# Values as the stationary operand in the attention product, softmax sums divided out at the sum over heads, and new ranks for the planner's lanes

### What is the reference?

```python
q = (h @ wq).reshape(b, s, H, HD)          # H = 16 heads, HD = 128
k = (h @ wk).reshape(b, s, H, HD)
v = (h @ wv).reshape(b, s, H, HD)
scores = jnp.einsum('bqhd,bkhd->bhqk', q, k) / np.sqrt(HD)
scores = jnp.where(causal, scores, -1e9)
attn = jax.nn.softmax(scores, axis=-1)
ao = jnp.einsum('bhqk,bkhd->bqhd', attn, v).reshape(b, s, H * HD) @ wo
x = x + ao
h = rmsnorm(x, ln2_w)                      # then router, experts, out = x + routed + shared
```

### What was edited?

Four things, in one edit:

1. `apply` swaps the operands: the values of a key block are stationary, the transposed probabilities of all query blocks that see it move (256 columns, 128 for the last key block of a chunk). The result comes out with the head's channels in partitions, so `even_out`, the PE part of `turn_out` and the tile `ao` go; ACT's copy to `aoT` reads the product's bank (`move_out`).
2. The softmax sum is no longer divided out there. `project_out` runs per head (two matmuls of 256 columns, one per query block), and DVE adds each head's result, scaled by the inverse sum, to the residual: two SCALAR_TENSOR_TENSOR of 128x256 per head in place of one TENSOR_TENSOR of 128x512 per four heads.
3. Buffers: three `aoT` (before four), four `hh` (before three), three `cw_rows` (before two).
4. All ranks, `EARLIER` and the PE estimate have new values, which gives every engine a new order.

```diff
-CW = 2
+CW = 3
...
-WO_GROUP = 4
+AOTS, HIDDENS = 3, 4
...
-    return "pe", sum(0.025 + 0.0019 * n for n in columns)
+    return "pe", sum(0.018 + 0.00172 * n for n in columns)
...
-        return [Lane(self.fetches(), 1.0, 1), Lane(self.decays(), 0.9), Lane(self.drives()), Lane(self.scans()),
+        return [Lane(self.fetches(), 1.30, 1), Lane(self.decays(), 0.80), Lane(self.drives(), 0.70), Lane(self.scans(), -0.10),
...
-EARLIER = {"pe": 0.0, "dve": 0.4, "act": 0.0, "pool": 1.0, "sp": 1.0}
+EARLIER = {'pe': 0.1, 'dve': 0.2, 'act': 0.7, 'pool': 1.0, 'sp': 1.0}
...
 # Tensor.apply
-                    for qb in queries_of(c, kb):
-                        at = i * SIZES[c] + qb * P
-                        mm = self.matmul(b[:, qb * HEAD:(qb + 1) * HEAD], moving[:, at:at + P],
-                                         tile[:, 1, kb * HEAD:(kb + 1) * HEAD], start=kb == 0 and qb == 0,
-                                         stop=kb == START[c] // P + qb, skip_group_check=True)
+                    seen = queries_of(c, kb)
+                    lo, hi = seen[0] * P, SIZES[c]
+                    mm = self.matmul(b[:, lo:hi], tile[:, 1, kb * HEAD:(kb + 1) * HEAD],
+                                     moving[:, i * hi + lo:(i + 1) * hi], start=kb == 0, stop=kb == last,
+                                     skip_group_check=True)
...
 # Tensor.project_out, now per head
+                e.wait_ge(aot_ready, c, h)
+                b = self.take(("wo", c, h), x4_ready, c, h)
                 for tb in range(blocks(c)):
+                    mm = self.matmul(b[:, tb * DIM:(tb + 1) * DIM], aot[head(c, h) % len(aot)][:, tb * P:(tb + 1) * P],
+                                     w_o[:, h, :], start=True, stop=True)
...
 # Scalar: even_out goes, turn_out becomes
+            def move_out(self, c, h):
+                e, g = self.e, head(c, h)
                 e.wait_value(av_mm, turns(c, h, key_groups(c) - 1))
+                e.wait_ge(wo_mm, *divmod(g - len(aot), HEADS))
+                self.activation(aot[g % len(aot)][:, 0:SIZES[c]], bank_of("ao", c, h)[:, 0:SIZES[c]],
                                 ACT.Copy).then_inc(aot_ready.sem, 1)
...
 # Vector.project_out
+                e.wait_ge(wo_mm, c, h)
+                e.wait_ge(inverted, c, h)
+                if h:
+                    e.wait_ge(x4_ready, c, h - 1)
...
+                for tb in range(blocks(c)):
+                    done = self.stt(x4[:, tb, :], b[:, tb * DIM:(tb + 1) * DIM], st[:, 2, tb:tb + 1], x[:, tb, :],
+                                    ALU.mult, ALU.add)
```

More of the change, by code:

```diff
@@ L402, in lanes @@
     def lanes(self):
-        return [Lane(self.first(), 1.0, 8), Lane(self.second(), 1.5, 16)]
+        return [Lane(self.first(), 0.80, 8), Lane(self.second(), 1.40, 16)]
     def softplus(self, c, g, given, use):
@@ L523, in lanes @@
     def lanes(self):
[L524 to L528, removed]
+        return [Lane(self.into_heads(), 1.20, 8), Lane(self.projections(), 0.60, 8), Lane(self.scores(), 0.90, 6),
+                Lane(self.products(), 1.00, 8), Lane(self.results(), 0.80, 8), Lane(self.experts(), 0.90, 2),
+                Lane(self.routing(), 1.00, 8), Lane(self.weights(), 1.30, 2),
+                Lane(self.hidden(), 1.00, 6),
+                Lane(self.weighed(), 1.10, 4), Lane(self.sums(), 1.40, 6)]
     def rms(self, c, r, given):
@@ L668, in routing @@
         for c in range(CHUNKS):
-            n, size, last = blocks(c), SIZES[c], ("x4", c, HEADS // WO_GROUP - 1)
+            n, size, last = blocks(c), SIZES[c], ("x4", c, HEADS - 1)
             yield from self.rms(c, 1, last)
@@ L738, in weave @@
     units = Units(p, reached)
-    lanes = [*Chain(p).lanes(), Lane(load_lane(p), 0.5), Lane(chore_lane(p), 0.5), *units.lanes(), *Attention(p).lanes()]
+    lanes = [*Chain(p).lanes(), Lane(load_lane(p), -0.90), Lane(chore_lane(p), 1.40), *units.lanes(), *Attention(p).lanes()]
     def places(stage):
@@ L1572, in apply @@
-                mm.then_inc(av_mm, 1)
-            def turn_out(self, c, h):
-                self.e.wait_ge(ao_ready, c, h)
-                b = self.take(("out", c, h), aot_ready, c, h)
-                self.turned(b, [(tb * P, ao[h % 2][:, tb, :]) for tb in range(blocks(c))]).then_inc(out_mm.sem, 1)
-            def project_out(self, c, g):
+                    seen = queries_of(c, kb)
[3 more added lines that the diff above has]
+                                     skip_group_check=True)
@@ L1580, in project_out @@
+                mm.then_inc(av_mm, 1)
+            def project_out(self, c, h):
                 e = self.e
-                e.wait_ge(aot_ready, c, (g + 1) * WO_GROUP - 1)
+                e.wait_ge(aot_ready, c, h)
                 e.wait_value(moe_in, MOE_IN)
-                b = self.take(("wo", c, g), x4_ready, c, g)
-                heads = range(g * WO_GROUP, (g + 1) * WO_GROUP)
+                b = self.take(("wo", c, h), x4_ready, c, h)
                 for tb in range(blocks(c)):
-                    mm = self.project(b[:, tb * DIM:(tb + 1) * DIM],
-                                      [aot[head(c, h) % len(aot)][:, tb * P:(tb + 1) * P] for h in heads],
-                                      [w_o[:, h, :] for h in heads])
+                    mm = self.matmul(b[:, tb * DIM:(tb + 1) * DIM], aot[head(c, h) % len(aot)][:, tb * P:(tb + 1) * P],
+                                     w_o[:, h, :], start=True, stop=True)
```

79 lines of the change are left out of this document (26 added, 53 removed).

### Where does the old version spend its time?

One profiled execution on the slowest core, in us unless ns is written; L12 is line 12 of the kernel. 1 busy time (PEld: TensorE's weight loads), 2 busy tenths in 40 slices (PEclk: granted clock), 3 DMA queues, 4 the chain that ended last, 5 costly groups with the idle time before them and its releaser, 6 DMA issues. The chain is left out here.

```text
span 1455.5 us, 18332 instructions
## 1 busy us (share of the span) xinstructions
PE 1155.7 (79%) x5864; PEld 912.0 (63%) x5864; DVE 1002.3 (69%) x1787; ACT 627.3 (43%) x1667; POOL 576.4 (40%) x471
## 2 busy tenths in 40 slices
PE   4557246684884889779989788899988989999797
PEld 2335123563773677557767576678867867787676
DVE  6888999889988879999985899633334333333333
ACT  5445545455664333577743543334432113433210
POOL 2566466764796557469950288300000000000000
PEclk9788779897897999979999899899999999999999
DMA  4752134432554555346631367333331642222154
GB/s 134 246 181 67 51 115 137 120 104 79 159 167 148 165 174 163 111 136 193 213 108 62 100 214 242 120 100 101 124 119 55 202 149 74 98 98 88 54 168 125
DMA packets 105440, 191.63 MB, mean 132 GB/s; under 512 B 11648, under 2 KB 42368, under 8 KB 105088
## 3 DMA queue, kind: packets, MB, share of 16 engines
q1 hardware_dynamic: 91520, 177.42, 39.1%
q10 hardware_dynamic: 13824, 13.05, 2.7%
HBM read 176.33 MB, written 14.09 MB: 131 GB/s over the span
## 5 line engine op out<-in xcount | busy, mean ns | idle before, releaser
L1953 DVE TENSOR_TENSOR_SCAN scan_banks<-scan_banks,h_end,drive 128x256 f32<-128x256 f32 x512 | 359.5, 744 | 15.2 <-ACT scan_banks L1680 8.3
L2301 POOL TENSOR_TENSOR sum<-sum,state 128x512 f32<-128x512 f32 x174 | 225.8, 1298 | 79.7 <-DVE state L1963 79.3
L2304 POOL TENSOR_TENSOR stats_b<-stats_b,neg_half 128x2 f32<-128x2 f32 x12 | 8.4, 702 | 521.7 <-DVE stats_b L2123 344.8
L2280 POOL TENSOR_TENSOR drive<-w0T,bc_rows 128x512 f32<-128x512 f32 x128 | 163.9, 1282 | 126.3 <-DVE scan_banks L1953 60.1
L2280 POOL TENSOR_TENSOR drive<-w1T,bc_rows 128x512 f32<-128x512 f32 x128 | 163.7, 1280 | 102.1 <-DVE scan_banks L1953 37.2
L2138 DVE TENSOR_REDUCE soft<-score_banks 128x1 f32<-128x128 f32 (+7 forms) x128 | 95.8, 753 | 132.8 <-PE score_banks L1546 132.5
L1544 PE MATMUL score_banks<-kv,qT 128*128 128x512 f32 (+3 forms) x384 | 155.4, 521 | 27.7 <-ACT probs L1842 25.0
L1963 DVE TENSOR_TENSOR state<-scan_banks,bc_rows 128x512 f32<-128x512 f32 x256 | 174.1, 680 | 0.1
L1394 PE MATMUL score_banks<-state,ident 128*128 128x256 f32 x256 | 84.6, 467 | 79.7 <-DVE state L1963 79.4
L1842 ACT ACTIVATE probs<-score_banks,soft 128x128 f32<-128x128 f32 (+7 forms) x128 | 94.8, 741 | 104.0 <-DVE soft L2138 103.9
L1680 ACT ACTIVATE scan_banks<-delta1T,a 128x256 f32<-128x256 f32 x256 | 111.9, 472 | 48.5 <-DVE state L1963 43.8
(11 more groups left out here) (206 smaller groups left out, 2108.4 us busy)
## 6 DMA issues: line engine op xcount, KB each, us to landing
bc_rows<-bc_rows SPq DMA_DIRECT2D x256, 256.0 KB, 3.6
streamed_w<-in_w_head SPq DMA_DIRECT2D x64, 384.0 KB, 5.0
expert_w<-in_w_moe SPq DMA_DIRECT2D x52, 384.0 KB, 5.2
kv_past<-kv ACTq DMA_DIRECT2D x48, 256.0 KB, 3.9
kv<-in_w_moe SPq DMA_DIRECT2D x32, 384.0 KB, 4.2
kv<-kv_past SPq DMA_DIRECT2D x16, 768.0 KB, 4.7
kv<-kv_past SPq DMA_DIRECT2D x16, 512.0 KB, 4.8
streamed_w<-in_w_moe SPq DMA_DIRECT2D x16, 384.0 KB, 4.7
```

Of the source, the lines that this page charges most:

```text
L1953: done = e.engine.tensor_tensor_scan(states, states, drive[g % len(drive)][:, i, 0:size], h_end[layer][:, n, kt:kt + 1], ALU.mult, ALU.add)
L2280: self.tt(drive[g % len(drive)][:, :, 0:size], w_of(layer, c)[:, PAIR * half:PAIR * (half + 1), 0:size], rows_of(g, c, 0), ALU.mult).then_ ...
L2301: self.tt(to, so_far, slot_of(c, layer, k), ALU.add).then_inc(added, 1)
```

### How fast was the old version?

| | |
|---|---|
| median of 3 runs (lowest to highest) | 1447.67 us (1444.29 to 1453.71) |
| profiled execution, its own time | 1456.77 us |
| its span, first to last instruction | 1455.5 us |
| busy: PE, DVE, ACT, POOL | 1155.7, 1002.3, 627.3, 576.4 us |
| mean granted TensorE clock | 0.926 of full speed |

### What happened to the run time?

Change in run time: -4.0%.

The changed kernel takes 1390.63 us (median of 4 runs, 1388.01 to 1393.36) against 1447.68 us before: a ratio of 0.960 with a 95% interval of 0.956 to 0.964. The forecast was 1391. The sum behind it holds in its large lines and not in all of its terms, and one premise of it, that DVE alone sets the first phase, did not stand up to the runs: at the end of that phase PE sets the pace. The mean granted TensorE clock is 0.933 of full speed in the profiled execution, 0.926 in the one before; that doesn't make the difference, since an execution of the kernel before at 0.933 (beside `fill_v8`) took 1444.67 us.

A forecast was written before the change was run, and what follows sets the result against it. DVE was taken to bound phase 1 and PE phase 2: 884.6 + 105 = 990 us, and 527.9 - 109 - 6 - 4 = 409. Span 1399, execution 1400, less 9.1 gives 1391 us; range over the cases 1355 to 1438.

The forecast's parts named there:

- Heads moved: Attention of chunk 2 moved ahead of the last weighing: 10.5 heads at 10.4 us each, phase 2 loses 109 us.
- DVE's work in the first phase: Up to the last weighing, additions, maxima, inverses and copies add 72.4 us, giving 884.6 us of DVE work.
- Idle time, 105: DVE's idle time up to the last weighing: 115.4 us before, taken as 105 since experts partly fill a hole.
- DVE sets it: Phase 1, up to the last weighing, is set by DVE (88% busy before), making it 990 us.
- Values stationary: Attention products in phase 2, 256 columns wide: 0.09 us saved per chunk-3 head; with transposes gone, -6 us in all.
- 0.32 per head: PE saving per head in phase 2 from wider products and dropped ao transposes; -6 us for 18.5 heads.
- Second phase: Behind the last weighing, set by PE: 527.9 - 109 - 6 - 4 = 409 us.
- From the profiled execution to the median: Whole kernel: span 1399, execution 1400, less the 9.1 us the earlier execution lay above its median, gives 1391 us.
- Saturation by share: Rival for phase 1: DVE's idle time grows with its work, 12.4% of the phase as before; 1411 us, chance 0.18.
- No overlap in the tail: Rival for the last 12.5 heads of phase 1: 15 us each, 56 us more; 1447 us, chance 0.09.
- Additions stop the scans: Rival for phase 1: 44 heads' additions each wait 1.65 us for PE, scans behind; +73 us, 1464 us, chance 0.07.
- Wide products cheap: Rival for attention products: half a 128-column product's cost is fixed, so 256 columns cost 0.334 us; 1379 us, chance 0.06.

The follow-up runs named there:

- fill_v8: Changed kernel with chunk 3's PE order rearranged around a head's two scores, third transpose group's copy on DVE, fourth's on ACT; 1378.53 us, ratio 0.952.
- narrow: Changed kernel with each 256-column attention product with the values cut into two of 128 columns, same order; 1393.33 us, ratio 0.961.
- alg_only: New attention product and per-head addition with the ranks, EARLIER, PE estimate and hh and cw_rows buffers of the kernel before; 1440.48 us, ratio 0.994.
- pe_early: Changed kernel with PE making each head's product with w_o twice in the three earlier chunks; 1423.95 us, ratio 0.983.

### Why was the prediction right, and where it was not?

- *Heads moved.* 10.6 heads by the order, as put. Their worth in the second phase was mis-sized: -109 forecast, -123 by the landmarks. Part of the difference is the product with `w_o`: before, it came for four heads at once, 3.7 us with its drain, and the first such group of chunk 2 stood behind the last scan (its addition is at 956.90 us) though three of its four heads had their softmax sums ahead of it. Their share of the product, some 2.8 us, moved on top; the other 11 us I did not trace.
- *DVE's work in the first phase.* 884.6 forecast, 873.6 measured. The form and the counts held (0.478 for 0.480). The step that failed is adding mean durations: about 0.09 us of each record lies under the next, so 88 additions took 34 us of the engine and not 42.2, which is most of the 11 us. The tail shows it too: 10.5 us of DVE's work per head forecast, 9.45 measured (47.27 for five).
- *Idle time, 105.* Measured 112.7 in the trace of the changed kernel, and 106 to 112 in the seven others of the same first phase. The term was near; in this one trace its error and that of DVE's work cancel, and the phase came to 986.2 for 990.
- *The premise "DVE sets it".* Only partly true: +32 us of DVE's work cost 22 to 29, +37 us of PE's 29 to 36. The forecast held because the change brought work to both engines in the mixture that the phase already had, not because PE had room in every stretch. That the tail would have both full was in the prediction, and 12 heads in 131.4 us (859.47 to 990.86), 10.95 each, are a little better than its 11.5; that PE, and not DVE, sets the pace there was not.
- *Values stationary.* The columns' cost was right (`narrow`), and the end of chunk 3 is as put: one copy waited for (0.47 us) and one head's product. But "0.32 per head" failed with its sign: a head of chunk 3 went from 12.56 to 12.99 us. PE's work per head fell by 0.19, and its waits grew by 0.63. The lower bound "nothing, if the waits of PE take it up" was still too kind, since a bound from work alone cannot see a new wait. PE now has 1.3 us of work between a head's scores and waits 1.01 for the exponential, and `alg_only` has such a wait with the old ranks too. `fill_v8` shows what the heads take with that mended, 12.24.
- *Second phase.* 409 forecast, 405.5 measured: the saving of the moved heads was put 14 us too low, that of the rest some 10 us (13 heads at 0.75) too high, and the two errors cancel by luck. "Four heads of chunk 3 in about 49 us", a sign of being right, did not come: they took 52.0.
- *From the profiled execution to the median.* Span 1399 forecast, 1391.7 measured, 7.3 less. Then I took off the 9.1 us by which one execution before lay above its median; the profiled execution after, 1393.36, lies 2.7 above. That offset belongs to one execution and should not be carried over. So the agreement of 1391 with 1390.6 is closer than its steps were, and to that degree luck.
- *Rivals.* Saturation by share (1411): no, idle time did not grow (106 to 113 us for 115). No overlap in the tail (1447): no, by the tail's rows. Additions stop the scans (1464): no, 4.4 us in place of 73, but `pe_early` shows the mechanism at work once the product is late. Wide products cheap: no, by `narrow`.

### What carries over to other kernels?

Where two in-order engines share a stretch, price moved work on both, and test the bound by adding work to each: the busier engine over the whole stretch need not be the one that pays, and a few iterations that follow each other evenly show which engine has no gap. Take an instruction's cost from the starts of neighbours, not from its mean duration. A wait for a hand-over goes only when every hand-over of the loop has enough work ahead of it: give the slow path (here ACT's queue) less to do, and don't only reorder its customers.

### What did the runs show of the hardware?

Records of DVE overlap: two instructions recorded at 0.478 us each start 0.39 us apart. A SCALAR_TENSOR_TENSOR of 128x256 with its operands in SBUF takes 0.48 us when POOL is idle and took some 1.47 in five cases beside an instruction of POOL (1.26 to 1.44 us long); with one operand in PSUM it took 0.48 even then (two at 217.62 us in the changed kernel's trace, with POOL busy from 217.67 to 218.94); its mean, 810 ns in one kernel and 578 in the next, comes from how often the two met. On PE, two products of 128 columns cost what one of 256 does within 2%: 0.89 us for four against 0.87 for two.
